# Class numbers of the next batch in a ViT tower block: products in column halves behind embedding pieces 4 and 5, in place of full width between two tiles' transposes

### What does this kernel compute?

```python
h = concatenate([cls_tok, tok(x, W)], axis=1)        # (8, 1 + 1024, 64)
E = layernorm(h)
Q, K, V = E @ WQ.T, E @ WK.T, E @ WV.T
S = Q @ K.T / sqrt(64)
P = exp(S - rowmax(S)) * where(S == 0, 0, tril)      # rowmax over all columns
h = h + (P / (sum(P) + 1e-9)) @ V
h = h + experts(layernorm(h))
```

### What was edited?

The class products of batch b + 1 move on TensorE from between the transposes of tiles 4 and 5 to behind embedding pieces 4 and 5, ahead of the folded keys. Each of the four products is made in two halves of 64 output rows (`by_halves`, as `o_group` does) in place of one of 128. They now wait for the copy of the transposed tokens themselves. ScalarE's copy of the class numbers moves from behind the copy of tile 4 to ahead of the copies of the folded keys.

```diff
@@ ScalarE, pairs
                 class_exp(b, 0)
 
+                sr_copy(b + 1, 1 - q, M1[:, 0:2 * NT])
                 g_copies(b + 1, 1 - q)
                 ln2_sq(b - 1)
                 pt_copy(b, 4)
-                sr_copy(b + 1, 1 - q, M1[:, 0:2 * NT])
                 expo(b, q, 6)
                 pt_copy(b, 5)
@@ TensorE
             def sr_early(b, q):
+                pe.wait_ge(et_done, at(b + 1))
                 pe.wait_ge(ot_done, at(2 * (b - 1)))
                 for i in range(QG):
-                    ins = pe.matmul(M1[:, 4 * i:4 * i + 4], eT[q][:, 128 * i:128 * i + 128], agT[:, :], **ON)
+                    ins = by_halves(M1, 4 * i, eT[q][:, 128 * i:128 * i + 128], agT[:, :])
                 ins.then_inc(sr_ready, 1)
@@ TensorE, pairs
                 if y_next:
                     y_piece(b + 2, q, 4)
                     y_piece(b + 2, q, 5)
+                sr_early(b + 1, 1 - q)
                 g_quarters(b + 1, 1 - q)
 
                 score(b, q, 6)
                 score(b, q, 7)
                 p_turn(b, 4, paired=True)
-                sr_early(b + 1, 1 - q)
                 p_turn(b, 5, paired=True)
                 u_group(b, q, 0, paired=True)
```

### Where does the old version spend its time?

The page is one execution under the profiler, slowest core; times in us unless marked ns, Lnnn a source line. Parts: engine busy times, 40 slices in busy tenths (PEclk is TensorE's granted clock), DMA queues, the critical chain, the costliest instruction groups (busy, mean ns, idle before and its releaser), DMA issues.

```text
span 369.5 us, 8190 instructions
## 1 busy us (share of the span) xinstructions
PE 348.9 (94%) x2810; PEld 163.2 (44%) x2810; DVE 262.8 (71%) x583; ACT 196.4 (53%) x404; POOL 130.8 (35%) x201
## 2 busy tenths in 40 slices
PE   4889999999999999999999999899999999999985
PEld 2555335345445445445445645444554333333321
DVE  3221777879979978988988989968735467666662
ACT  0123456557657557557558578765845333445310
POOL 7060020543563553563563573545505600000000
PEclk9997899999999999999999999999969999999998
DMA  6999570830900900900000000000000011110012
GB/s 156 223 219 200 105 135 2 174 55 4 224 5 6 219 4 1 211 17 0 0 3 3 0 2 0 3 2 0 3 1 2 2 28 30 30 28 13 18 30 57
DMA packets 28991, 20.44 MB, mean 55 GB/s; under 512 B 12280, under 2 KB 28832, under 8 KB 28960
## 3 DMA queue, kind: packets, MB, share of 16 engines
q1 hardware_dynamic: 28352, 19.91, 26.9%
q10 hardware_dynamic: 608, 0.12, 0.2%
HBM read 17.93 MB, written 2.10 MB: 54 GB/s over the span
## 4 chain that ended last, share of the span: by engine, by line
PE 87%; issue 3%; ACT 3%; DMA 2%; DVE 2%; POOL 1%; ACTq 1%; DVEq 0%; POOLq 0%
PE Sp L1436 15%; PE PTB L1448 8%; PE Sp L1583 8%; PE MM L1491 8%; PE MM L1721 7%; PE PTB L1699 7%; PE MM L1358 6%; PE MM L1361 5%; PE MM L1420 2%; DMA c0B<-in_cls_tok_dram 2%; PE MM L1335 2%; PE MM L1339 2%; PE PTB L1407 1%; PE Sp L1741 1%; PE MM L1731 1%
## 5 line engine op out<-in xcount | busy, mean ns | idle before, releaser
L1436 PE MATMUL Sp<-eT,G 64*64 64x512 f32 x512 | 65.1, 613 | 0.7 <-issue 0.6
L595 ACT ACTIVATE PT<-PTB 128x512 f32<-128x512 f32 (+3 forms) x88 | 38.7, 485 | 43.6 <-PE PTB L1448 40.8
L451 POOL TENSOR_SCALAR_AFFINE_SELECT EP<-EP 128x128 f32<-128x128 f32 x64 | 24.3, 381 | 100.2 <-ACT EP L658 92.3
L962 DVE TENSOR_SCALAR_CACHE_REDUCE EP<-Sp,sr 128x1024 f32<-128x1024 f32 x32 | 40.4, 1279 | 8.7 <-PE Sp L1436 8.7
L962 DVE TENSOR_SCALAR_CACHE_REDUCE SN<-Sp,sr 128x1024 f32<-128x1024 f32 x32 | 39.9, 1277 | 3.9 <-PE Sp L1436 3.9
L1436 PEld LDWEIGHTS Sp<-eT,G 64*64 64x64 f32 x512 | 17.4, 133 | 32.2 <-issue 31.6
L1583 PE MATMUL Sp<-E2T,W1f 64*64 64x512 f32 x224 | 31.1, 651 | 0.0
L1491 PE MATMUL MM<-PT,e 128*64 128x512 f32 (+3 forms) x168 | 30.1, 494 | 0.0
L972 DVE SCALAR_TENSOR_TENSOR SN<-SN,EP 128x384 f32<-128x384 f32 (+7 forms) x32 | 27.3, 854 | 3.8 <-ACT EP L665 2.6
L1256 DVE SCALAR_TENSOR_TENSOR EP<-PTB,negc,PTd 128x512 f32<-128x512 f32 x28 | 19.7, 746 | 14.0 <-PE PTB L1699 14.0
L665 ACT ACTIVATE EP<-SN,negm 128x256 f32<-128x256 f32 (+6 forms) x31 | 23.3, 752 | 0.0
(11 more groups left out here) (340 smaller groups left out, 674.5 us busy)
## 6 DMA issues: line engine op xcount, KB each, us to landing
XW<-in_x_dram SPq DMA_DIRECT2D x6, 1024.0 KB, 10.8
X<-in_x_dram SPq DMA_DIRECT2D x6, 1024.0 KB, 9.4
out_dram<-xc SPq DMA_DIRECT2D x8, 256.0 KB, 2.6
XW<-in_x_dram SPq DMA_DIRECT2D x2, 576.0 KB, 7.6
X<-in_x_dram SPq DMA_DIRECT2D x2, 576.0 KB, 14.0
XW<-in_x_dram SPq DMA_DIRECT2D x2, 448.0 KB, 11.3
X<-in_x_dram SPq DMA_DIRECT2D x2, 448.0 KB, 13.4
EP<-in_L_tok_W_dram SPq DMA_DIRECT2D x2, 144.0 KB, 2.9
```

Of the source, the lines that this page charges most:

```text
L451: pool.affine_select(out=blk_, in_=blk_, compare_op=ALU.is_ge, fill=0.0, base=0, pattern=[[-1, 128]], channel_multiplier=1).then_inc(tri_d ...
L595: return act.activation(dst, src, ACT.Copy)
L962: dve.tensor_scalar(W4[p % 4], Sp[p % 2][:, :], -SCALE, sr[q][:, place(t), 0:1], ALU.mult, ALU.min, accum_out=negm[q][:, t:t + 1]).then_in ...
L1436: ins = pe.matmul(Sp[p % 2][64 * s:64 * s + 64, CH * c:CH * c + CH], G[q][rows, 128 * t + 64 * s:128 * t + 64 * s + 64], eT[q][rows, :], **ON)
```

### What were the times without the change?

| what | value |
|---|---|
| time, median of 3 runs | 368.54 us (368.23 to 370.55) |
| the profiled execution | 371.24 us, its span 369.5 us |
| granted TensorE clock, mean of the span | 0.979 |
| TensorE busy | 348.9 us, 94% of the span |
| VectorE, ScalarE, GpSimd busy | 71%, 53%, 35% |
| TensorE's share of the chain that ended last | 87% |
| a ScalarE copy of 128x512 f32 from PSUM (the 12 copies of `UT`) | 596 ns each |
| `sr_early` in the span | 48 matmul records, from 85.8 to 224.5 us |

### What was expected?

TensorE was taken to set the pace: 0.45 us put in less 0.05 given back, net 0.4 us a batch, 2.0 us over five batches (0.5%), forecast 370.4 us, 8 times in 10 between 368.3 and 372.0.

### Did it help?

The kernel now needs 0.61% more time.

With the change the kernel took 369.13 us, the median of 14 runs (367.78 to 372.72); the kernel before took 368.38 us beside it (14 runs, 365.32 to 371.28). The ratio, which goes by fast executions alone, is 1.0061, 95% interval [1.0032, 1.0089]: slower by 0.6%, about 2.2 us. It is not the quotient of the two medians, which stand only 0.75 us (0.2%) apart; single runs of either kernel spread over 5 to 6 us, so the size of so small a difference is better read from the traces.

The account below looks back on a forecast made before the run.

Parts of the forecast that it names:

- What is taken out: Between tiles 4 and 5 on TensorE: removing the 0.82 us class products gives back only 0.05 us a batch.
- What is put in: Ahead of the folded keys on TensorE: sixteen half-width records add 0.45 us a batch.
- The net: TensorE over a whole batch: what is put in less what is taken out, 0.4 us more.
- Batch 6 pays nothing: In batch 6 a following wait of 0.64 us for ScalarE takes up the added time, leaving five batches to pay.
- No new wait for the products: Class products in the new place: VectorE's bank read ends at 137.46, before the embedding pieces end at 138.6.
- ScalarE's copy of the class numbers for nothing: The moved copy falls into ScalarE's idle time on either side; no time added.
- The two other ways: Alternatives to the forecast: tile 4's copy not holding tile 5 back (366.6 us), or a lower granted clock (slower).
- A gain of 0.33 us a batch: Between tiles 4 and 5: tile 5 starts when the products are gone; about 0.33 us less a batch, 366.6 us.
- A lower granted clock by the standing gap: TensorE's idle gap before tile 5 could lower the granted clock for a while; slow side, no size given.

### Why was the prediction right?

The prediction was that the time grows by about half a per cent, to 370.4 us from 368.54, since the change takes the class products out of a gap in which TensorE would otherwise stand still and puts them where it is busy all the time. The mechanism is shown and the forecast growth holds: the ratio is 1.0061, interval [1.0032, 1.0089], and in the traces five batches of the loop took 1.81 us longer (138.29 to 140.10), where 2.0 had been forecast. The absolute time came out 1.3 us lower than forecast, at 369.13 us, and the medians alone, 0.75 us apart, would not have told the size. (The prediction's own sum, 2.0 us on 368.54, would have made it 370.5.)

- **What is taken out is worth almost nothing: right.** The prediction gave 0.05 us a batch for products that hold TensorE for 0.82 us, because the first transposes of tile 5 go to the PSUM bank of tile 4's first ones and must wait until ScalarE has copied that bank out. Before, the products filled that time and no wait was to be seen. After, tile 5's transposes start 1.34 us behind tile 4's rather than 1.42, and TensorE is idle for 0.58 us ahead of them until ScalarE's copy is done. With three of the four products left out of the kernel before and nothing else changed, the distance was 1.34 us again, behind a wait of 0.46 us. This is the main cause of the result: where they stood the products filled a wait, and only 0.08 us of their 0.82 came back.
- **What is put in costs its full length: right, but two sizes were off, and in part they cancel.** The prediction took 0.45 us for sixteen half-width records, less than the 0.51 us of the value products (the kernel's other products in such halves, with 64 moving columns), as only four columns move here. They took 0.51 us too: fewer columns saved nothing. Against that, the embedding pieces ahead of them made way 0.10 us sooner (1.62 us instead of 1.72), which the prediction did not foresee, so the batch grew by 0.42 us at this point. That this lies so near 0.45 is partly luck. The Trainium skill, on the page "TensorEngine Tiling (Array Packing)", section "Instruction Overhead", says that a matmul with one moving column has the same latency as one with sixty; the equal 0.51 us for 4 and for 64 columns agree.
- **The net: right.** 0.4 us a batch was forecast; 0.42 less 0.08 and some hundredths make 0.36 us in batch 3 (27.65 to 28.01).
- **Batch 6 pays nothing: right.** A wait of 0.64 us for ScalarE in that batch was forecast to take the delay up; it shrank to 0.18 us, and the batch took 9.22 us to the end of that wait (9.21 before).
- **No new wait for the products: right in batches 1 to 5, missed in batch 6.** The prediction looked only at VectorE's read of the bank. The products also depend on ScalarE's copy of the transposed tokens, which it did not name; in batch 3 that copy ends 0.48 us before they start. In batch 6, which has no embedding piece ahead of them, they wait 0.39 us for it; the folded keys, which stood first there before, had waited 0.48 us for it, and so the new wait cost nothing.
- **ScalarE's copy of the class numbers for nothing: right.** In batch 3 ScalarE has 0.86 us of idle time behind it.
- **The two other ways did not come.** A gain of 0.33 us a batch, if the copy of tile 4 does not hold tile 5 back, is ruled out by the waits of 0.58 and 0.46 us. A lower granted clock by the standing gap was named for the slow side; the granted clock of the loop is 1.00 in both traces.

Width and place pull apart cleanly. With the halves alone, in the old place, the kernel took as long as before (ratio 0.999, interval [0.995, 1.003]); with the new place alone, at full width, it took 1.3% longer (1.013, interval [1.006, 1.020]). So the halves save nothing in the gap, and about 0.57 us a batch outside it (batch 3 took 28.58 us at full width and 28.01 in halves). The place is what made the kernel slower, and the halves kept it from being worse.

What the gap can hold is another matter than its length. With one of the two embedding pieces moved from ahead of the class products into the gap, the kernel took as long as with the change alone (1.007, interval [1.003, 1.011]): the piece needed 0.96 us in a gap of about 0.65, and the class products, no longer held up by it, ran into ScalarE's copy of the transposed tokens and waited 0.29 us.

### What carries over to other kernels?

A busy engine with no waits in its rows can still be at a wait's limit: work between two users of the same buffer may just fill the time of the copy that frees it, and then it costs nothing where it is. Before moving or shortening such work, take the time from the first user's start to the earliest start of the second behind the copy that it needs (here 1.34 us); only what exceeds it comes back (here 1.42 less 1.34), while in a stretch without idle time the moved work costs its whole length (here 0.51 us, of which 0.10 came back from its neighbour). Before filling a gap from another place, look at what stands behind the filler in its old place, and whether that can start sooner at all.

### What did the runs show of the hardware?

What a group of matmuls takes from TensorE changed with the groups beside it, most often where those use another part of the array (full width, column halves or quarters). The sixteen records of 128x64 weights took 0.51 us behind a group of column halves and ahead of quarters, but 0.65 us between full-width transposes. The five transposes of tile 4 hold TensorE for 0.60 us ahead of full-width products, and for 0.69 ahead of halves. The eight full-width products took 0.82 us between transposes and 0.98 us between halves and quarters. The embedding pieces, themselves halves, took 1.72 us ahead of quarters or full-width products, and 1.62 ahead of halves. Each of these differences is between about 0.1 and 0.16 us. It does not show everywhere: the four transposes ahead of the value products took 0.53 us, and four ahead of other transposes 0.52. The Trainium skill, on the page "TensorEngine Tiling (Array Packing)", section "Key Properties", says that changing the tiling mode drains TensorE; most of these numbers agree with it in direction, but no run here measured a change-over by itself, and that it is the cause is not shown.
